# Two 8-bit attentions of a four-layer chain in another order of work, with bulk keys and values for the second

### What does this kernel compute?

```python
def attn(q, k, v, mask=None):
    logits = jnp.einsum('bqhd,bkhd->bhqk', q, k) / jnp.sqrt(jnp.asarray(q.shape[-1], q.dtype))
    if mask is not None:
        logits = logits + mask
    p = jax.nn.softmax(logits, axis=-1)
    o = jnp.einsum('bhqk,bkhd->bqhd', p, v)
    return o.reshape(o.shape[0], o.shape[1], -1)
h = layer_norm(x, ln1_g, ln1_b, 1e-06)
q8, s, sm = quant_act(h)
q = quant_linear(q8, s, sm, wq1, bq1).reshape(b, n, H, D)
k = quant_linear(q8, s, sm, wk1, bk1).reshape(b, n, H, D)
v = quant_linear(q8, s, sm, wv1, bv1).reshape(b, n, H, D)
a = attn(q, k, v)
a8, sa, sma = quant_act(a)
x = x + quant_linear(a8, sa, sma, wo1, bo1)
h = layer_norm(x, ln2_g, ln2_b, 1e-05)
q8, s, sm = quant_act(h)
q = quant_linear(q8, s, sm, wq2, bq2).reshape(b, n, H, D)
t = cond.shape[1]
k = (cond @ wk2.T + bk2).reshape(b, t, H, D)
v = (cond @ wv2.T + bv2).reshape(b, t, H, D)
a = attn(q, k, v, mask[:, None, :, :])
a8, sa, sma = quant_act(a)
x = x + quant_linear(a8, sa, sma, wo2, bo2)
```

### What was edited?

`int8` takes the place of `attention` for self8 and cross8. Its sweep, `sweep6`, has one stage more: tile i+4 is normalised, i+3 rounded and turned, i+2 projected, i+1 scored, i exponentiated and multiplied with values, i-1 finished. Turned queries with the maximum row have a buffer of their own (`mT`), beside the plain ones (`qT`). The exponentials of a tile are one instruction. In cross8 VectorE adds the mask ahead of the maximum for all four banks at once; the turned mask is put into the banks by TensorE (`all_masks`, a matmul with the identity) and the turned scores accumulate onto it. Keys and values of cross8 are made ahead of both attentions by a new stage, `contexts8`, in 32 passes of 256 tokens, stored to DRAM and loaded tile by tile.

```diff
+def sweep6(eng, body):
+    def flags(i):
+        return [0 <= i + d < B for d in (4, 3, 2, 1, 0, -1)]
+    for i in range(-4, 4):
+        body(i, i % 2, *flags(i))
+    with eng.Fori(0, (B - 8) // 2) as r:
+        for u in (4, 5):
+            body(r * 2 + u, u % 2, True, True, True, True, True, True)
+    for i in range(B - 4, B + 1):
         body(i, i % 2, *flags(i))
...
+def contexts8():
...
+M = B * T // 256
...
+sp.dma_start(at(kt8_dram[0:256], i, 0, 256).rearrange("(m p) q -> p m q", p=128),
+             ks[:, u]).then_inc(k8_out.up(), 16)
+for q in range(4):
+    sp.dma_start(at(kt8_dram[256:C], i, 64 * q, 64), km[32 * q:32 * q + LAST, u, :]).then_inc(k8_out.up(), 16)
...
+dst = v8_dram[256 * i:256 * i + 256] if type(i) is int else v8_dram[bass.ds(i * 256, 256)]
+sp.dma_start(dst.rearrange("(m p) f -> p m f", p=128),
+             vs[:, u].rearrange("p m h d -> p m (h d)")).then_inc(v8_out.up(), 16)
...
+@block.tensor
+def _(pe):
...
+for m in range(2):
+    for c in range(2):
+        mm(ps[:, 4 * u + m, 0:256], wk[:, c, 128 * m:128 * m + 128], ctx[:, u, c, :], c)
+for m in range(2):
+    for c in range(2):
+        mm(ps[:, 4 * u + 2 + m, 0:C], ctx[:, u, c, 128 * m:128 * m + 128], wv[:, c, :], c)
+for m in range(2):
+    r = slice(32 * m, 32 * m + LAST)
+    mm(ps[:, 4 * u + m, 0:256], wks[r, :], ctx[r, u, 2, :], 2)
+for m in range(2):
+    r = slice(64 + 32 * m, 64 + 32 * m + LAST)
+    mm(ps[:, 4 * u + 2 + m, 0:C], ctx[r, u, 2, 128 * m:128 * m + 128], wvs[r, :], 2)
+for c, kk in chunks(C):
+    for q in range(4):
+        last = mm(ps[32 * q:32 * q + LAST, 4 * u, 256:320], wkm[0:kk, c, :], ctx[0:kk, u, c, 64 * q:64 * q + 64], c)
+last.then_inc(made8.up(), 1)
...
+def int8(kind, eps):
...
+src = kt8_dram[:, T * j:T * j + T] if type(j) is int else kt8_dram[:, bass.ds(j * T, T)]
+src = src.rearrange("(c j d) q -> d j c q", j=4, d=D)
+for jj in range(4):
+    sp.dma_start(kT[32 * jj:32 * jj + D, u], src[:, jj]).then_inc(k8_in.up(), 16)
+sp.dma_start(mask[:, u].rearrange("p g q -> p (g q)"), dr(t["masks"], j)).then_inc(mask_in.up(), 16)
...
+src = v8_dram[T * j:T * j + T] if type(j) is int else v8_dram[bass.ds(j * T, T)]
+sp.dma_start(hd[:, u, 2 * H:3 * H, :].rearrange("p h d -> p (h d)"), src).then_inc(v8_in.up(), 16)
...
+@block.gpsimd
+def _(g):
...
+def body(i, u, N4, N, F, S, A, T_):
+    w, j, f = 1 - u, i - 1, i + 2
+    if S and not own:
+        g.wait_ge(*mask_in.after(i + 1))
+        hold(g)
+        g.tensor_scalar(mask[:, w], mask[:, w], ROOT, None, ALU.mult).then_inc(mask_up.up(), 1)
+    if N:
+        round_pool(g, i + 3, w, a, C, n_int, n_hi, n_cor)
+    if T_:
+        round_pool(g, j, w, b, C, t_int, t_hi, t_cor)
+    if F:
+        if later(f, 2):
+            g.wait_ge(*top_turned.after(i))
+        for n, (x0, x1) in enumerate([(0, 24), (24, 32)] if own else [(0, 16)]):
+            g.wait_ge(*swed.after(f, n))
+            g.tensor_tensor(hd[:, u, x0:x1, 0:D], tmp[:, x0:x1, :],
+                            brow[:, D * x0:D * x1].rearrange("p (h d) -> p h d", d=D),
+                            ALU.add).then_inc(headed.up(), 1)
+    if N4:
+        norm_pool_a(g, i + 4, u, s, eps)
+    if F and own:
+        if later(f, 2):
+            g.wait_ge(*valued.after(i))
+        g.tensor_tensor(hd[:, u, 2 * H:3 * H, 0:D], tmp[:, 2 * H:3 * H, :],
+                        brow[:, 2 * C:3 * C].rearrange("p (h d) -> p h d", d=D),
+                        ALU.add).then_inc(headed.up(), 1)
+    if T_:
+        g.wait_ge(*y_res.after(j))
+        g.tensor_tensor(xb(j), y[:], bo[:], ALU.add).then_inc(x_new.up(), 1)
+    if N4:
+        norm_pool_b(g, i + 4, u, s)
+sweep6(g, body)
...
+@block.vector
+def _(v):
...
+def body(i, u, N4, N, F, S, A, T_):
+    k, w, j, f = i + 1, 1 - u, i - 1, i + 2
+    if N:
+        round_vector(v, i + 3, w, s.row[:, w, :], a, normed, n_amax, n_s, n_rs, n_round, n_int)
+    if T_:
+        heads_o = ps[:, 6, :].rearrange("p (h d) -> p h d", d=HP)
+        v.wait_ge(*o_turned.after(j))
+        v.reciprocal(rec[:], heads_o[:, :, D:D + 1]).then_inc(o_rec.up(), 1)
+        v.wait_ge(*o_rec.after(j))
+        v.tensor_tensor(by_slot(o[:].rearrange("p (h d) -> p h d", d=D)),
+                        heads_o[:, :, 0:D].rearrange("p (j c) d -> p j c d", c=4),
+                        rec[:].rearrange("p (j c) a -> p j c a", c=4).broadcast_to((128, 4, 4, D)),
+                        ALU.mult).then_inc(o_done.up(), 1)
+        round_vector(v, j, w, o[:], b, o_done, t_amax, t_s, t_rs, t_round, t_int)
+    if F:
+        flat = tmp[:].rearrange("p h d -> p (h d)")
+        for n, (x0, x1) in enumerate(spans):
+            v.wait_ge(*projected_.after(f, n))
+            if later(f, 1):
+                v.wait_ge(*headed.after(f - 1))
+            v.scalar_tensor_tensor(out=flat[:, x0:x1], in0=ps[:, 4 + n, 0:x1 - x0], scalar=a.s[:, u:u + 1],
+                                   in1=swr[:, x0:x1], op0=ALU.mult, op1=ALU.mult).then_inc(swed.up(), 1)
+    if S:
+        v.wait_ge(*scores_all.after(k))
+        src = ps[:, 0:4, :].rearrange("p j (c k) -> p j c k", c=4)
+        if not own:
+            v.wait_ge(*mask_up.after(k))
+            v.tensor_tensor(ms[:], ps[:, 0:4, :].rearrange("p b (c k) -> p (b c) k", c=4),
+                            mask[:, w, 0:1, :].broadcast_to((128, 16, 128)), ALU.add).then_inc(added.up(), 1)
+            v.wait_ge(*added.after(k))
+            src = ms[:].rearrange("p (j c) k -> p j c k", c=4)
+        v.wait_ge(*q_turned.after(k))
+        v.tensor_reduce(by_slot(hd[:, w, 0:H, D:D + 1])[:, :, :, 0], src, X, ALU.max,
+                        negate=True).then_inc(maxed_all.up(), 1)
+    if N4:
+        norm_vector_a(v, i + 4, u, s)
+    if T_:
+        v.wait_ge(*out_proj.after(j))
+        if later(j, 1):
+            v.wait_ge(*x_new.after(j - 1))
+        v.tensor_tensor(y[:], ps[:, 7, 0:C], swo[:], ALU.mult).then_inc(y_sw.up(), 1)
+        v.wait_ge(*y_sw.after(j))
+        v.scalar_tensor_tensor(out=y[:], in0=y[:], scalar=b.s[:, w:w + 1], in1=xb(j),
+                               op0=ALU.mult, op1=ALU.add).then_inc(y_res.up(), 1)
+    if N4:
+        norm_vector_b(v, i + 4, u, s)
+sweep6(v, body)
...
+@block.scalar
+def _(act):
...
+def body(i, u, N4, N, F, S, A, T_):
+    k, w, j = i + 1, 1 - u, i - 1
+    if S:
+        act.wait_ge(*q_turned.after(k))
+        if later(k, 1):
+            act.wait_ge(*scores_all.after(i))
+        act.copy(qT[:].rearrange("p c q -> p (c q)"), ps[:, 4, :]).then_inc(q_cols.up(), 1)
+        if own:
+            if later(k, 2):
+                act.wait_ge(*scores_t_all.after(j))
+            act.copy(kT[:, w].rearrange("p c q -> p (c q)"), ps[:, 5, :]).then_inc(k_cols.up(), 1)
+    if A:
+        act.wait_ge(*scores_t_all.after(i))
+        if later(i, 1):
+            act.wait_ge(*valued.after(j))
+        act.activation(P[:].rearrange("p b q -> p (b q)"), ps[:, 0:4, :].rearrange("p b q -> p (b q)"),
+                       ACT.Exp, scale=1.0 / ROOT).then_inc(exped.up(), 1)
+    if N:
+        round_scalar(act, i + 3, w, a, C, n_round, n_int, act_turned)
...
+    if A:
+        act.wait_ge(*valued.after(i))
+        if later(i, 1):
+            act.wait_ge(*o_turned.after(j))
+        act.copy(oT[:].rearrange("p c q -> p (c q)"), ps[:, 6, :]).then_inc(o_up.up(), 1)
+    if S:
+        act.wait_ge(*top_turned.after(k))
+        if later(k, 1):
+            act.wait_ge(*scores_t_all.after(i))
+        act.copy(mT[:].rearrange("p c q -> p (c q)"), ps[:, TOP, :]).then_inc(top_up.up(), 1)
+sweep6(act, body)
...
+@block.tensor
+def _(pe):
...
+def all_masks(w, lo_, hi_):
+    for jj in range(lo_, hi_):
+        mm(ps[:, jj, :].rearrange("p (c q) -> p c q", c=4), identf[:],
+           mask[:, w, 1:2, :].broadcast_to((128, 4, 128)), start=True, stop=False, skip_group_check=True)
+def body(i, u, N4, N, F, S, A, T_):
+    k, w, j, f = i + 1, 1 - u, i - 1, i + 2
+    if S:
+        pe.wait_ge(*headed.after(k, READY))
+        if N4 or N or F:
+            pe.wait_ge(*act_up.after(f))
+        last = head_turns(4, hd[:, w, 0:H, :].rearrange("p h d -> p (h d)"))
+        if own:
+            last = head_turns(5, hd[:, w, H:2 * H, :].rearrange("p h d -> p (h d)"))
+        last.then_inc(q_turned.up(), 1)
+    if A:
+        pe.wait_ge(*top_up.after(i))
+        for c in range(4):
+            for jj in range(4):
+                r = slice(32 * jj, 32 * jj + D + 1)
+                last = mm(ps[:, jj, 128 * c:128 * c + 128], kT[r, u, c, :], mT[r, c, :],
+                          start=own, stop=True, skip_group_check=True)
+        last.then_inc(scores_t_all.up(), 1)
+    if T_:
+        pe.wait_ge(*o_up.after(j))
+        head_turns(6, oT[:].rearrange("p c q -> p (c q)")).then_inc(o_turned.up(), 1)
+    if F:
+        pe.wait_ge(*act_up.after(f))
+        if S:
+            pe.wait_ge(*q_cols.after(k))
+            if own:
+                pe.wait_ge(*k_cols.after(k))
+        for n, (x0, x1) in enumerate(spans):
```

(194 more changed lines are left out.)

109 lines of the change are left out of this document (added).

### Where does the old version spend its time?

How to read it: one execution, slowest core, us unless ns; L and a number is a source line. 1 busy time by engine, 2 the same in 40 slices (tenths; PEclk the granted TensorE clock), 3 DMA queues, 4 the chain that set the end, 5 groups by cost and what they waited for, 6 DMA issues and landing times. The chain is left out here.

```text
span 8460.1 us, 173274 instructions
## 1 busy us (share of the span) xinstructions
PE 6393.4 (76%) x57464; PEld 4022.2 (48%) x57464; DVE 4418.8 (52%) x8304; ACT 3543.9 (42%) x9002; POOL 2361.2 (28%) x3450
## 2 busy tenths in 40 slices
PE   3777667677667789999999997225798225779999
PEld 2444444444423356777777733113444113444544
DVE  6666566666678821333343344776744676721111
ACT  1444333333345511444344422996611996611111
POOL 2444333333345500000000044551133551111111
PEclk9888777777755589999999998557999557989999
DMA  2000000000000045111111112332222332210000
GB/s 75 0 0 0 13 17 16 15 16 16 15 9 0 0 142 187 36 37 37 40 37 37 35 77 83 111 111 66 68 102 102 111 111 72 72 32 9 11 8 11
DMA packets 304462, 409.01 MB, mean 48 GB/s; under 512 B 109248, under 2 KB 200512, under 8 KB 304096
## 3 DMA queue, kind: packets, MB, share of 16 engines
q1 hardware_dynamic: 304352, 407.56, 15.6%
HBM read 238.60 MB, written 168.83 MB: 48 GB/s over the span
## 5 line engine op out<-in xcount | busy, mean ns | idle before, releaser
L1497 ACT ACTIVATE junk<-ps,bias,const 128x128 bf16<-128x128 f32 x2048 | 959.4, 1366 | 6.4 <-DVE bias L1451 6.2
L1497 ACT ACTIVATION_READ_ACCUMULATOR junk<-ps,bias,const 128x1 f32 x2048 | 939.5, 1113 | 0.0
L1526 PE MATMUL ps<-kT,qT 32*128 32x128 bf16 x2048 | 155.7, 303 | 675.4 <-ACT qT L1510 439.9
L1433 POOL TENSOR_SCALAR nat<-nat,const 128x288 f32<-128x288 f32 x384 | 545.6, 1430 | 407.9 <-DMA nat<-qkv_dram 391.6
L615 POOL TENSOR_TENSOR hd<-tmp,brow 128x432 f32<-128x432 f32 x256 | 278.6, 1098 | 1041.5 <-DVE tmp L768 656.0
L1761 PE MATMUL ps<-actT,wu 128*128 128x512 f32 x1152 | 516.5, 600 | 3.4 <-ACT actT L1743 3.4
L918 PE MATMUL ps<-identf,hd 128*128 128x128 f32 x1536 | 302.7, 351 | 200.4 <-DVE hd L663 170.3
L1448 DVE TENSOR_REDUCE negm<-ps 128x8 f32<-128x1024 f32 x256 | 313.4, 1224 | 255.3 <-PE ps L1526 255.2
L1346 PE MATMUL ps<-wqkv,actT 128*128 128x432 f32 (+3 forms) x1152 | 445.2, 510 | 0.0
L1526 PEld LDWEIGHTS ps<-kT,qT 32*128 32x128 bf16 x2048 | 88.6, 126 | 742.4 <-ACT junk L1497 701.7
L1734 ACT ACTIVATE gel<-ps,bu 128x512 f32<-128x512 f32 x144 | 91.9, 684 | 807.2 <-PE ps L1768 807.2
(11 more groups left out here) (264 smaller groups left out, 15766.3 us busy)
## 6 DMA issues: line engine op xcount, KB each, us to landing
qkv_dram<-nat SPq DMA_DIRECT2D x128, 432.0 KB, 2.4
nat<-qkv_dram SPq DMA_DIRECT2D x128, 432.0 KB, 3.3
q_dram<-hd SPq DMA_DIRECT2D x128, 384.0 KB, 2.4
v_dram<-vs SPq DMA_DIRECT2D x64, 512.0 KB, 3.3
hd<-q_dram SPq DMA_DIRECT2D x128, 256.0 KB, 2.6
ctxT<-ctxT SPq DMA_DIRECT2D x128, 192.0 KB, 2.3
hv<-v_dram SPq DMA_DIRECT2D x128, 136.0 KB
kt_dram<-ks SPq DMA_DIRECT2D x64, 256.0 KB, 2.2
```

Source lines behind the costliest of these rows:

```text
L1433: last = g.tensor_scalar(r, r, const[:, 3 + m:4 + m], const[:, 8 + m:9 + m], ALU.mult, ALU.max)
L1497: last = act.activation(junk[:, n, :], ps[:, 2 * h + b_, 128 * c:128 * c + 128], ACT.Exp, bias=bias[:, u, n:n + 1], scale=const[:, 6:7], a ...
```

### What were the times without the change?

| | us |
|---|---|
| median of three runs | 8461.01 |
| lowest, highest | 8459.31, 8467.58 |
| the profiled execution, its own time | 8462.21 |
| its span in the trace | 8460.1 |
| TensorE busy | 6393.4 (76%) |
| TensorE weight load busy | 4022.2 (48%) |
| VectorE busy | 4418.8 (52%) |
| ScalarE busy | 3543.9 (42%) |
| GpSimd busy | 2361.2 (28%) |

### What happened to the run time?

The edit saved 2.6% of the run time.

The changed kernel takes 8239.84 us (median of three runs, 8223.26 to 8249.38) against 8461.01 us: a ratio of 0.9735, with a 95% interval from 0.9721 to 0.9749. It is 221 us faster; the forecast was 381 us, and the time lies above the stated range.

A forecast was written before the change was run, and what follows sets the result against it. A ring between engines, no engine being full, was taken to bound both attentions. 8461 - 160 (self8) - 435 (cross8) + 205 (new stage) + 10 (filling the sweeps) = 8081 us; predicted 8080 us, between 7940 and 8200 us.

The forecast's parts named there:

- The new stage at 6 us a pass: Context stage ahead of both attentions: 32 passes of 6 us and loads, adding 205 us.
- a stage that waits for its transfers: Slower case: new stage at 13 us a pass, 420 us, attentions near 13.9 and 18 us; 8731 us, chance of slower 0.03.
- Self8 from 13.9 to 11.4 us a tile: First attention, 64 tiles: same work reordered, VectorE's 8.9 us plus a 2.5 us gap; 160 us go.
- a gap of 2.5 us: Both attentions: VectorE waits each tile while GpSimd adds output bias and applies gain and shift, estimated 2.5 us.
- this ring: Self8: a loop through VectorE and GpSimd expected to be left as the limit, 11.4 us a tile.
- Cross8 from 20.4 to 13.6 us: Second attention, 64 tiles: about 10.5 us of VectorE work plus the 2.5 us gap, tile put at 13.6 us; 435 us go.
- the turned mask's move off VectorE: Cross8: the turned mask's addition, 2.36 us a tile, leaves VectorE, counted as a gain.
- The four mask matmuls: Cross8 on TensorE: four matmuls of 512 columns at 0.92 us, 3.7 us a tile, half behind the score path.
- The context matmuls: Cross8 on TensorE: projections of keys and values from context, some 5 us a tile, counted as gone.
- The clock, which the sum kept fixed: Both attentions: granted clock quoted as 0.87 and 0.75 before the change; no term for a change in it.
- The way to the other side: How it could end slower: new stage waiting for transfers, 13 us a pass, 8731 us; chance of slower 0.03.

### Why was the prediction wrong?

The forecast was 8080 us (7940 to 8200); measured were 8239.84 us. **The main cause of the measured gain is the new sweep of the two attentions, 367 us; 154 us of it went back because keys and values got a stage of their own.** The first attention (self8), whose matmuls are the same in another order, went from 910 to 814 us, 96 us. With the second (cross8) alone put back into its old sweep, keys and values still loaded, it took 1212 us against 941 us: the new sweep is worth 271 us there. Keys and values in bulk took 1343 - 1212 = 131 us off cross8 and cost a stage of 285 us, a loss of 154 us. 154 - 271 - 96 = -213 us, the difference of the two spans. What the new sweep removed is waits: in self8 TensorE's 2.1 us a tile for exponentials (130.5 us in 61 waits), in cross8 its 2.6 us a tile for the maximum (158.5 us in 60) and VectorE's 4.5 us for the projections (267.5 us in 60). The 271 us hold a loss: with the turned mask added by VectorE instead of TensorE, cross8 took 909 us (one run). This split follows one path (bulk first, then the sweep); the new sweep with the projections left inside was not run, so what bulk is worth in it stays open, and the parts of the sweep (order, one more stage, whole instructions) were not run one by one.

The stages miss the forecast by 80 us (new stage), 64 us (self8) and 33 us (cross8).

- **The new stage at 6 us a pass, 205 us in all: the step that failed most.** It took 285 us. Its 32 passes took 269 us, 8.4 us each: 6.5 us of TensorE work (207.6 us / 32) and 1.9 us of waiting for contexts (61.2 us / 32, in 15 waits); the rest of the 285 us lies ahead of the first pass and behind the last. I had named a stage that waits for its transfers only as the way to a slower kernel and left it out of the sum. With two buffers the read of the next context is issued only behind the stores of the pass before the one in work; with four buffers and reads three passes ahead the stage took 186 us, and the kernel 0.9613 of the time before instead of 0.9735. The granted clock was 0.99 instead of 0.81 with it, and the same matmuls took 168 instead of 208 us. The Trainium skill, in "TensorE: Matmul & The Clock Gate", section "HAM oscillation — how this bites in real kernels", describes matmul bursts that fall back to the lower clock at every wait for a load. The trace of the changed kernel agrees: after a wait of 3.87 us for a context the first eight matmul records of a pass took 3.75 us, and 1.99 us in the pass before, which had not waited.
- **Self8 from 13.9 to 11.4 us a tile, 160 us: right in kind, too large.** The stage gave 96 us; its rounds take 12.4 us. The forecast was VectorE's 8.9 us of work plus a gap of 2.5 us in which GpSimd makes the next row. Measured are 8.3 us of work (530.5 us / 64) and a gap of 2.35 us, and with gain and shift moved ahead of the residual self8 fell from 814 to 765 us, so this ring is there. What the sum left out is that the ring also passes through TensorE: VectorE waits another 0.95 us a tile for the output projection. In TensorE's order that projection stands behind a wait of its own, 2.0 us a tile, for VectorE to empty the bank of the projected queries. That makes 11.6 us; the other 0.8 us of a round are not put down to one cause. The granted clock in self8 fell from 0.87 to 0.78, and how much of the missing 1 us is the clock is not separated.
- **Cross8 from 20.4 to 13.6 us, 435 us: nearly right in size, 402 us measured, in part by luck.** The terms were 10.5 us of VectorE's work and the gap of 2.5 us, 13.0 us, and 0.6 us that nothing was named for. Measured are 9.7 us of work (621.2 us / 64), 2.35 us of gap and 1.5 us of waiting for the output projection (87.4 us / 58), in a round of 14.1 us: work priced too high stood in for a wait that was left out. I booked the turned mask's move off VectorE as a gain. It is a loss: with VectorE adding it cross8 took 909 us (one run), with TensorE 941 us, with the turned mask left out 855 us. The four mask matmuls were priced at 3.7 us a tile and took 4.8 us (309.0 us / 64). The price holds for the second two of a tile (1.88 us, ahead of the turned scores); the first two, between values and output projection, took 3.48 and 3.22 us in two neighbouring rounds. With no turned mask at all VectorE's wait for the output projection is gone, and the round is 1.3 us shorter. With the mask on VectorE its 2.29 us addition falls into the gap in which GpSimd makes the next row, and the wait for that row is gone; the next scores then also wait for the addition and not for the exponentials, and what this alone is worth was not run. The context matmuls (some 5 us of TensorE a tile) were booked as time gone: in the old order, taking them out gave 131 us, 2 us a tile, since they had filled a gap before GpSimd's correction columns.
- **The clock, which the sum kept fixed.** In cross8 less work on TensorE came with a lower granted clock: 0.84 with the masks (783 us busy) and 0.66 without (640 us busy, so 143 us less where 309 us of matmuls were removed); in the old order 0.74 with the context matmuls and the turning of keys, 0.57 without. Of the masks' time about half came back as slower matmuls of the rest (474 us became 640 us). Self8 shows that the clock does not simply follow the busy share: the same matmuls in a shorter time (910 to 814 us) were granted 0.78 instead of 0.87, and in a shorter time still (765 us, with gain and shift ahead of the residual) 0.83. What sets it in these sweeps stays open. The granted clock of a stretch is a mean over its two levels, 2.4 and 1.2 GHz.
- **The way to the other side that was named as the likely one, a stage that waits for its loads, was half met:** 8.4 us a pass, not 13, beside the 6 of the sum.

### What carries over to other kernels?

When work is lifted out of a pipelined sweep into a stage of its own, price both sides from waits: what the work hid in the sweep, and whether the new stage's loads are issued early enough to keep TensorE fed. When moving an operation from one engine to another, run the kernel with it on neither: the two costs (here 86 us on TensorE and 54 us on VectorE) are then read against the same base. Where in an engine's order the operation stands counts for more than how busy the engine is: the mask on VectorE, at 762 us busy of 909, was cheaper because it lay in a gap. Do not book removed matmuls at their full time where TensorE is not full: in cross8 about half of it came back at a lower granted clock, and that clock has to be read from a run of each stage.

### What did the runs show of the hardware that I had not expected?

- The same 1536 matmul records were granted a clock of 0.81 in a stage with 71.4 us of load waits and of 0.99 without those waits; eight records of one shape took 3.75 us behind a wait of 3.87 us and 1.99 us in a pass without one.
- A float32 matmul of 512 columns against the identity took 0.94 us in the fast stretches (two, as four records, in 1.88 us), and 1.2 us in the mean of cross8 (309.0 us / 256).
- VectorE's maximum over 2048 columns took 2.28 us from PSUM (self8) and 2.29 us from SBUF (cross8); the source made no difference.
